# Linear attention and a gated MLP on eight cores: exp(k) times v per head on two column halves of the array, and the first token sums loaded behind the V stage

### What is the reference?

```python
# x: (16, 2048, 1024) fp32; H = 16 heads of 64; HIDDEN = 3072
x = x + attn(layernorm(x))
x = x + ffn(layernorm(x))

def attn(x):                      # has a layernorm and a residual of its own
    xn = layernorm(x)
    q, k, v = xn @ Wq.T + bq, xn @ Wk.T + bk, xn @ Wv.T + bv
    q = softmax(q, axis=head_dim)
    k = softmax(k, axis=tokens)
    attn = einsum('bnhd,bnhl->bhdl', k, v)     # one 64x64 matrix per head
    y = einsum('bnhd,bhdl->bnhl', q, attn)
    return x + y

def ffn(x):                       # int weights times 1/127
    return (silu(x @ wg.T) * (x @ wu.T)) @ wd.T
```

### What was edited?

The 8 matmuls of a chunk become 16, one for each head. The first head of a pair writes PSUM partitions 0 to 63, the second 64 to 127, each 64 columns wide, so all heads of a sequence fit into one bank, and VectorE scales them in two instructions instead of four. The seven first `nx` loads no longer wait for the last Q matmul but for the last exp(k) times v product, and they are issued ahead of the first two `ring` loads, which still wait for Q.

```diff
             for p in range(NDT):
-                i = e.matmul(pb[b0 + p // 4][:, tile128(p % 4)], ek[:, j, tile128(p)], vs[:, j, tile128(p)],
-                             start=c % CPS == 0 and p % 4 == 0, stop=c % CPS == CPS - 1, skip_group_check=True)
+                for q in range(2):
+                    head = slice(128 * p + 64 * q, 128 * p + 64 * q + 64)
+                    i = e.matmul(pb[b0][64 * q:64 * q + 64, 64 * p:64 * p + 64], ek[:, j, head], vs[:, j, head],
+                                 start=c % CPS == 0 and p == 0, stop=c % CPS == CPS - 1, skip_group_check=True)
             i.then_inc(*e_attend(c))
...
-            for n in range(2):
-                for q in range(2):
-                    rows = slice(64 * q, 64 * q + 64)
-                    e.tensor_tensor(
-                        out=att[rows, s, 4 * n:4 * n + 4, 64 * q:64 * q + 64],
-                        in0=pb[b0 + n][rows, :].rearrange("p (a b) -> p a b", b=128)[:, :, 64 * q:64 * q + 64],
-                        in1=rk[rows, s, 4 * n:4 * n + 4].unsqueeze(2).to_broadcast([64, 4, 64]),
-                        op=OP.mult).then_inc(*e_att(s, n, q))
+            for q in range(2):
+                rows = slice(64 * q, 64 * q + 64)
+                e.tensor_tensor(out=att[rows, s, :, 64 * q:64 * q + 64],
+                                in0=pb[b0][rows, :].rearrange("p (a b) -> p a b", b=64),
+                                in1=rk[rows, s, :].unsqueeze(2).to_broadcast([64, NDT, 64]),
+                                op=OP.mult).then_inc(*e_att(s, 1, q))
...
             if before >= 0:
                 w.wait_ge(*e_prod.at(ff(before // 7, NPAIR - 1, 1), SEQ[before % 7]))
+            elif b:
+                w.wait_ge(*e_proj.at("q", NBLK * NDT - 1))
             else:
-                w.wait_ge(*e_proj.at("q", NBLK * NDT - 1))
+                w.wait_ge(*e_attend.at(NCH - 1))
             e.dma_start(out=nx[i].rearrange("p j v a t -> p j (v a t)"),
                         in_=s_n[b, n].transpose([1, 0, 2])).then_inc(*d_nx[i](b, n))
 
+        for n in range(7):
+            load_nx(0, n)
         load_ring(0)
         load_ring(1)
-        for n in range(7):
-            load_nx(0, n)
```

### What did one profiled run look like?

The page is one execution under the profiler, slowest core; times in us unless marked ns, Lnnn a source line. Parts: engine busy times, 40 slices in busy tenths (PEclk is TensorE's granted clock), DMA queues, the critical chain, the costliest instruction groups (busy, mean ns, idle before and its releaser), DMA issues.

```text
span 2999.4 us, 41252 instructions; the slowest of 8 cores (2977.8 to 2999.4 us)
## 1 busy us (share of the span) xinstructions
PE 2911.1 (97%) x14026; PEld 1405.9 (47%) x14026; DVE 1476.6 (49%) x2204; ACT 908.0 (30%) x1195; POOL 544.3 (18%) x458
## 2 busy tenths in 40 slices
PE   6999999999999997999999999999899999999999
PEld 2444445555445543544455444444344444444444
DVE  5665544333202231555455545554233457777775
ACT  2222111000023332444344434443122323333331
POOL 0010122222111111222222222222122211100000
PEclk9999999999999998999999999999999999999999
DMA  6876778687845447556866666665734373444442
GB/s 194 223 230 203 215 219 228 194 218 178 214 155 173 158 155 221 179 182 183 237 201 189 183 204 204 198 183 168 244 116 117 101 256 141 141 141 141 145 153 97
DMA packets 336301, 545.95 MB, mean 182 GB/s; under 512 B 83776, under 2 KB 225616, under 8 KB 335200
## 3 DMA queue, kind: packets, MB, share of 16 engines
q1 hardware_dynamic: 316256, 474.03, 51.4%
q0 software_dynamic: 19552, 69.28, 8.2%
q10 hardware_dynamic: 288, 0.01, 0.0%
HBM read 348.73 MB, written 196.62 MB: 182 GB/s over the span
## 4 chain that ended last, share of the span: by engine, by line
PE 88%; DMA 5%; DVE 3%; SPq 2%; issue 2%; ACT 1%; DVEq 0%; POOL 0%; ACTq 0%; POOLq 0%
PE pb L530 53%; PE pb L329 19%; PE pb L491 11%; PE pb L377 2%; PE pb L455 2%; DMA nx<-s_n 2%; DMA s_g<-hf 1%; PE pb L464 1%; SPq L1502 1%; DMA wb<-wd 1%; DMA wkst<-Wk 0%; DMA s_wd<-wb 0%; DMA xt<-hl 0%; DMA hb<-s_g 0%; SPq L1514 0%
## 5 line engine op out<-in xcount | busy, mean ns | idle before, releaser
L530 PE MATMUL pb<-nx,ring 128*128 128x512 bf16 x5376 | 1182.0, 380 | 30.7 <-DMA nx<-s_n 25.3
L530 PEld LDWEIGHTS pb<-nx,ring 128*128 128x128 bf16 x5376 | 526.1, 98 | 650.5 <-issue 42.1
L329 PE MATMUL pb<-w,xt 128*128 128x512 bf16 x3024 | 665.1, 381 | 6.8 <-DMA xt<-hl 6.8
L530 PE MATMUL pb<-wdn,hr 128*128 128x512 bf16 x2688 | 582.3, 380 | 5.4 <-DMA wdn<-s_wd 3.1
L329 PEld LDWEIGHTS pb<-w,xt 128*128 128x128 bf16 x3024 | 297.0, 98 | 362.2 <-issue 17.9
L530 PEld LDWEIGHTS pb<-wdn,hr 128*128 128x128 bf16 x2688 | 263.3, 98 | 324.3 <-issue 8.5
L1155 ACT COPY ps<-pb 128x512 f32<-128x512 f32 x336 | 195.1, 584 | 603.5 <-PE pb L530 601.8
L491 PE MATMUL pb<-xt,w 128*128 128x512 bf16 x1536 | 338.0, 380 | 0.0
L1298 POOL TENSOR_TENSOR ps<-ps 128x512 f32<-128x512 f32 x112 | 150.3, 1342 | 1007.2 <-ACT ps L1155 1007.1
L491 PEld LDWEIGHTS pb<-xt,w 128*128 128x128 bf16 x1536 | 150.6, 98 | 174.7 <-issue 1.4
L1302 POOL TENSOR_TENSOR ps<-ps 128x512 f32<-128x512 f32 x112 | 156.8, 1400 | 399.1 <-ACT ps L1155 399.1
(11 more groups left out here) (99 smaller groups left out, 2066.1 us busy)
## 6 DMA issues: line engine op xcount, KB each, us to landing
ring<-s_wgu SPq DMA_DIRECT2D x96, 896.0 KB, 5.7
s_g<-hf SPq DMA_DIRECT2D x192, 256.0 KB, 6.9
hb<-s_g SPq DMA_DIRECT2D x64, 768.0 KB, 6.3
x<-x SPq DMA_DIRECT2D x64, 512.0 KB, 7.1
xt<-s_xT SPq DMA_DIRECT2D x64, 512.0 KB, 7.1
nx<-s_n SPq DMA_DIRECT2D x28, 1024.0 KB, 15.2
s_wgu<-wb SPq DMA_DIRECT2D x24, 896.0 KB, 4.6
s_xT<-xt POOLq DMA_DIRECT2D x32, 512.0 KB, 4.9
```

The lines of the kernel that those rows point to most:

```text
L329: i = e.matmul(pb[bank], tile[:, a, k, :], wsl[slot][:, b, k, hs[h]], start=k == 0 and (a, b) == (0, 0), stop=last, skip_group_check=True)
L530: i = e.matmul(bank, lhsT, rhs, start=m in OPENS and n == 0, stop=n == len(pairs) - 1, skip_group_check=True)
```

### How long did it take before?

| | |
|---|---|
| time, median of 3 runs | 3090.69 us (2998.97 to 3208.97) |
| the profiled execution: time, span of its slowest core | 3000.98 us, 2999.4 us |
| spans of the 8 cores | 2977.8 to 2999.4 us, granted clock 0.992 to 0.994 |
| TensorE busy | 2911.1 us (97%) |
| VectorE, ScalarE, GpSimd busy | 49%, 30%, 18% |
| DMA | 182 GB/s over the span |
| 400 to 790 us (V stage): TensorE busy, VectorE busy, DMA share | 386.90 us, 158.17 us, 0.81 |
| `ring<-s_wgu`, 896 KB: median from issue to landing | 5.7 us |
| `nx<-s_n`, 1024 KB: the first seven, issued from 1142.4 to 1159.1 us | 17.7 us (median) |
| TensorE idle before the gate and up products, put down to `nx<-s_n` | 25.3 us, 11 times |

### Did it help?

The kernel now needs 0.69% less time.

The changed kernel took 2982.78 us (median of 5 runs), the kernel before 3032.88 us (median of the 5 runs that it has now). Both medians contain runs in which part of the chip ran at a lower clock; the undisturbed runs compared give a ratio of 0.9931, 95% interval 0.9903 to 0.996: faster by 0.7%, about 21 us of 3000. The profiled execution took 2977.29 us; its cores span 2954.5 to 2975.8 us, against 2977.8 to 2999.4 before, at granted clocks of 0.991 to 0.993.

What follows compares the result with a forecast made beforehand. TensorE was taken to bound the kernel where the change acts, busy 386.9 of 390 us in the V stage. From 3001 us, 12 for the loads and 14 for the products were subtracted, giving 2975 us, range 2945 to 3070.

Steps and rivals of the forecast that it cites:

- enough slack for a shorter V: V stage: DVE and DMA (0.81 busy) were said to have enough slack for a V stage 4% shorter.
- the term of 14: Products exp(k) times v in the V stage: 14 us saved, a little under half of the possible gain on 64.1 us.
- The loads: the step that failed: Between Q and gate and up: the 14.9 us wait becomes about 6, later nx waits go, some 12 us saved.
- The base: the second step that failed: Whole kernel: the forecast time was reckoned from 3001 us for the kernel before.
- The strongest way to the slower side: V stage products: a record keeps 90 ns or more, products take 96 us or longer, total about 3021 us; over 2% slower 0.04.

### Why the time fell by 0.7%, and where the prediction was right and wrong

**The main cause: the two column halves work at the same time.** The V stage is bound by TensorE, so what its products lose in time the stage loses too: 381.2 to 364.2 us, 17.0 us, the largest part of the gain. With the changed products and the old loads V took 364.0 us. With the same small matmuls put on one half alone it took 389.7 us, longer than the 128x128 products that compute twice as many elements. On one half a record starts every 58 ns, on two every 29 ns. The Trainium skill, TensorEngine Tiling (Array Packing), section Tiling Modes, says that different tiles can load weights and multiply in parallel; the trace agrees, with 29 ns against 58.

**The size of that saving.** The prediction bounded the products' 64.1 us by 32 if the halves overlap fully and 64 if they don't, and took 14 us of the 32, because the instructions double. Inside a chunk the halves do overlap fully, with 29 ns a record for 58. The doubled issue set no limit: the busy time of the products fell by 27.2 us. Two other things kept 10 of these from the stage. Busy time isn't time on the path: a chunk went from 12.15 to 11.54 us, 0.6 less, where the busy length fell by 0.80, since the old products overlapped the next projection more and the new ones start 0.1 us later. From the first chunk to the thirtieth that makes 17.2 us (355.6 to 338.4), and the last two chunks add nothing to it. There TensorE waits for VectorE's `vs`, as it did before, and, on seven of the eight cores, 1.2 to 2.2 us for GpSimd's running sum `esum` (before: on two cores, at most 0.9).

**What was given back behind V.** The stretch from the last product to the end of Q grew by 2.7 us, and with the products changed alone by 3.5; with the loads changed alone it didn't. Half of it is a longer wait for the first `xt` load of Q: 2.2 us on the mean of the cores, 0.8 before. The other half is the clock. After these waits seven of the eight cores ran the first 7 to 14 matmuls of Q 0.43 us apart instead of 0.22 (before: two cores, 3 and 5 matmuls); on the slowest core the granted clock was 0.54 in the 3.4 us from 774.1 us on. The prediction had said that VectorE and the DMA engines have enough slack for a shorter V and had put nothing down for this. Why the `xt` load comes later isn't shown; the DMA share of the slowest core between 400 and 790 us is 0.84, 0.81 before. So 17.0 - 2.7 = 14.3 us stay of the products, and that the term of 14 held is in part luck: it was right through a loss that it didn't have and a limit that isn't there.

**The loads: the step that failed.** The prediction removed the 14.9 us wait after Q and put 6 us in its place, the usual landing of a ring load (5.7 us), and so saved 12. The wait in fact went from 13.5 to 12.2 us on the mean of the cores, 1.3 us less. Two things were wrong in this step. First, it let the seven token sums, 7 MB, land during the last 20 to 30 us of Q. On the slowest core they were issued from 1106.2 us on and the last landed at 1137.8, 31.6 us later, and only 22.4 of these lay ahead of Q's end at 1128.6. The times of before said as much: issued from 1142.4 to 1159.1 us, with 17.7 us to landing, they took 34 us. Second, the 5.7 us is the median over 96 loads, nearly all of them inside the gate and up products, where the mean DMA share is 0.60. Here the DMA share was 0.97 from 1115 us to Q's end, and the first ring load was issued with some 9 us of token sums still ahead of it and landed 11.9 us later. That is the time of a load behind a backlog, not of a load. With the two first ring loads issued early and ahead of the token sums, and nothing else changed, the wait fell to 1.4 us on every core, the stretch up to the first transpose became 10.1 us shorter, and the shortest run 2968.79 us. So nothing was wrong with moving the token sums forward; the order that came with it, the load needed first placed last, spent most of its worth.

**What the loads did bring.** The later nx waits vanished, 5.3 us of them (20.2 - 14.9) on one core of before. From Q's last start to the first transpose the stretch went from 44.9 to 36.7 us, 8.2 us with the 1.3 included; with the old products and the changed loads it was 37.7 us, with the changed products and the old loads 44.3. The term was set at 12 and measured 8.2.

**The sum.** Parts: -17.0 in V, +2.7 behind it, -8.2 after Q, and about -1.8 in all other places, where neither part of the change acts; that these last are noise isn't shown. That is -24 us on the mean span of the cores; the compared runs say -21. The prediction's sum was -26.

**The base: the second step that failed.** The forecast of 2975 us was close to the profiled 2977.29 us, because it started from the profiled execution of before, 3000.98 us, near its shortest run (2998.97). Against the median that the prediction had, 3090.69 us, it announces a gain of 3.7%, and against the median of the later five runs, 3032.88 us, one of 1.9%; the argument supports only 0.9, and 0.7 was measured. The text should have given the ratio as its forecast, and the spread of the base apart from it. The strongest way to the slower side, that small matmuls keep a pace of 90 ns or more, isn't seen even on one half: 58 ns.

### What carries over to other kernels?

The small fp32 matmuls of this kernel, each with its own weight load, gained from being spread over the two column halves in turn, and only from that: on one half they were slower than the larger matmuls they replace. When loads are moved forward, the one that is needed first goes first; a landing time taken from a stretch where the queues have room doesn't price a load that joins megabytes in flight, and the time from the first issue to the last landing, 34 us here, says how early they must start. A saving in busy time is checked by the step from one chunk to the next, where overlap at both ends counts. And before a new idle time is explained, the weight loads of its line are counted against the matmuls: where matmul records are missing, the gap isn't there.

### What was not expected of the hardware?

- Sixteen products of 64x64 blocks on one column half cost more than eight of 128x128: a chunk took 12.47 us against 12.15, V 389.7 against 381.2. A record starts every 58 ns instead of every 111.5, so the pace alone would make them nearly equal. Most of the rest stands where projections and products meet, with one half and with two: the first product starts 309 ns after the last projection (216 before), its second record 49 ns late, and the next projection 154 ns after the last record, where the step between records on one half is 58.
- TensorE's granted clock fell in the wait after Q: 0.65 of full speed on average over the 12.4 us in which it stood idle, and the first 8 gate and up matmuls took 3.57 us, with 1.89 us for the same 8 later. The granted clock of these 3.5 us was 0.50, the lower of its two levels, 1.2 GHz for 2.4. With the wait at 1.4 us the first 8 took 1.89 us at once.
